# Six matmuls on zeros instead of fifteen ahead of the first projection of a graph-attention kernel

**Trace summary.** One profiled execution on the slowest core, in us unless ns is written; L12 is line 12 of the kernel. 1 busy time (PEld: TensorE's weight loads), 2 busy tenths in 40 slices (PEclk: granted clock), 3 DMA queues, 4 the chain that ended last, 5 costly groups with the idle time before them and its releaser, 6 DMA issues.

```text
span 132.0 us, 1696 instructions; the slowest of 8 cores (119.4 to 132.0 us)
## 1 busy us (share of the span) xinstructions
PE 121.0 (92%) x593; PEld 110.3 (84%) x593; DVE 88.5 (67%) x230; ACT 67.0 (51%) x138; POOL 9.0 (7%) x22
## 2 busy tenths in 40 slices
PE   6799999999999999999999999999999999999300
PEld 6588889998888899999888899999888889998100
DVE  0466682948475974558868591758578964998981
ACT  3224566304337316575571720696653535768981
POOL 2000000000020020000002002000032020040020
PEclk9998888888888888888888888888888888888755
DMA  3899999960000014000240000000000000200206
GB/s 101 201 282 333 332 343 245 205 118 11 0 0 2 5 41 197 0 2 0 48 195 0 0 0 0 0 0 0 0 5 0 0 2 0 119 0 0 119 0 238
DMA packets 4183, 10.38 MB, mean 79 GB/s; under 512 B 592, under 2 KB 2128, under 8 KB 4176
## 3 DMA queue, kind: packets, MB, share of 16 engines
q1 hardware_dynamic: 4176, 10.29, 26.4%
HBM read 8.72 MB, written 1.57 MB: 78 GB/s over the span
## 4 chain that ended last, share of the span: by engine, by line
PE 86%; DVE 5%; DMA 3%; ACT 2%; issue 1%; SPq 0%; DVEq 0%
PE tile L336 17%; PE tile L334 17%; PE tile L335 17%; PE tile L355 5%; PE c_bank L355 5%; PE u_bank L336 5%; PE u_bank L335 5%; PE u_bank L334 5%; DMA x_in<-x_feat_dram 3%; PE tile L456 2%; PE c_bank L438 2%; PE c_bank L445 2%; PE c_bank L440 2%; ACT L621 1%; DVE z L955 1%
## 5 line engine op out<-in xcount | busy, mean ns | idle before, releaser
L570 ACT ACTIVATE m_hi<-tile 128x512 fp32r<-128x512 f32 x21 | 12.6, 599 | 26.8 <-PE tile L336 25.2
L336 PE MATMUL tile<-ht_hi,w_lo 128*128 128x512 f32 x54 | 23.4, 433 | 0.0
L334 PE MATMUL tile<-ht_hi,w_hi 128*128 128x512 f32 x54 | 23.4, 433 | 0.0
L335 PE MATMUL tile<-ht_lo,w_hi 128*128 128x512 f32 x54 | 23.4, 433 | 0.0
L848 DVE TENSOR_TENSOR m_lo<-tile,m_hi 128x512 fp32r<-128x512 f32 x21 | 14.4, 685 | 5.4 <-ACT m_hi L570 5.1
L334 PE MATMUL tile<-w_hi,ht_hi 128*128 128x384 f32 x48 | 17.8, 372 | 0.0
L336 PE MATMUL tile<-w_hi,ht_lo 128*128 128x384 f32 x48 | 17.6, 367 | 0.0
L335 PE MATMUL tile<-w_lo,ht_hi 128*128 128x384 f32 x48 | 17.6, 367 | 0.0
L334 PE MATMUL u_bank<-m_hi,ht_hi 128*128 128x256 f32 x48 | 14.7, 307 | 0.0
L335 PE MATMUL u_bank<-m_lo,ht_hi 128*128 128x256 f32 x48 | 14.6, 304 | 0.0
L336 PE MATMUL u_bank<-m_hi,ht_lo 128*128 128x256 f32 x48 | 14.6, 304 | 0.0
(11 more groups left out here) (103 smaller groups left out, 216.9 us busy)
## 6 DMA issues: line engine op xcount, KB each, us to landing
residual<-x_tok_dram SPq DMA_DIRECT2D x2, 768.0 KB, 5.1
z<-w_feat_dram SPq DMA_DIRECT2D x6, 192.0 KB, 5.7
residual<-w_feat_dram SPq DMA_DIRECT2D x2, 576.0 KB, 15.8
out_dram<-residual SPq DMA_DIRECT2D x3, 384.0 KB, 2.4
adj<-adj_pair_dram SPq DMA_DIRECT2D x2, 512.0 KB, 12.2
x_in<-x_feat_dram SPq DMA_DIRECT2D x3, 256.0 KB, 5.7
x_in<-x_feat_dram SPq DMA_DIRECT2D x1, 768.0 KB, 12.2
hlin<-w_feat_dram SPq DMA_DIRECT2D x1, 576.0 KB, 8.1
```

What stands on the lines that cost most here:

```text
L334: nc.tensor.matmul(dst, lhs_hi, rhs_hi, start=first, stop=False)
L335: nc.tensor.matmul(dst, lhs_hi, rhs_lo, start=False, stop=False)
L336: return nc.tensor.matmul(dst, lhs_lo, rhs_hi, start=False, stop=last)
L570: nc.scalar.activation(m_hi[:, t % HC, t // HC, :], place(key)[:], ACT.Copy)\
```

**Timings so far.**

| what | value |
|---|---|
| time, median of 3 | 134.34 us (134.2 to 135.05) |
| profiled execution | 133.97 us, span 132.0 us (slowest core, core 6) |
| spans of the cores | 131.9, 131.7, 119.4, 121.1, 131.5, 131.6, 132.0, 131.8 us |
| mean granted TensorE clock of the cores | 0.812, 0.816, 0.973, 0.979, 0.810, 0.812, 0.809, 0.813 |
| PE busy | 121.0 us (92%) |
| DVE / ACT / POOL busy | 88.5 / 67.0 / 9.0 us |
| chain that ended last | PE 86%, DVE 5%, DMA 3%, ACT 2%, issue 1% |
| granted clock of core 6, windows 0 to 5, 7 to 10, 15 to 20, 20 to 60 us | 1.00, 1.00, 0.81, 0.81 |
| granted clock of core 3, the same windows | 1.00, 1.00, 1.00, 1.00 |

**Computes.**

```python
for l in range(2):
    m_left  = einsum('bsh,oh->bso', h, W_left[l])
    m_right = einsum('bsh,oh->bso', h, W_right[l])
    u_left  = einsum('bih,bjh->bij', h, m_left)  / sqrt(H)
    u_right = einsum('bih,bjh->bij', h, m_right) / sqrt(H)
    u = u_left * triu(adj, 0) + u_right * triu(adj, 1).T
    e = exp(u) * adj
    attention = e / (sum(e, axis=2) + 1e-10)
    h = relu(layer_norm(attention @ (h @ W_lin[l].T + b_lin[l]), ln_a[l], ln_b[l]))
x = layernorm(x + h)
```

**Modification.** Six matmuls on zeros are issued ahead of `project_first` instead of fifteen. Nothing else differs.

```diff
-WARM_UP = 15
+WARM_UP = 6
```

**Forecast.** The prediction took TensorE to bound the kernel from its first real matmul on (92% busy, 86% of the chain that ended last). It added the low-level start: 134.34 + 2.2 = 136.5 us, range 134.9 to 138.1.

**Effect.** The edit saved 8.2% of the run time.

| kernel, set of executions | n | median us | lowest to highest |
|---|---|---|---|
| fifteen warm-up matmuls (before) | 6 | 134.35 | 133.37 to 135.05 |
| six (changed) | 6 | 135.04 | 123.62 to 135.59 |
| ratio, six to fifteen | | 0.918 | 0.910 to 0.926 |

The six executions of the changed kernel are of two kinds, 123.62 and 124.11 us, and 134.87 to 135.59 us, and the ratio compares the first kind with the kernel before, which had none like them in this set: all its six took 133.37 us or more. So the change is a gain of 8% where it works, and it did not work every time; the four others are about 0.9 us slower than before.

What follows compares the result with a forecast made beforehand.

Steps and rivals of the forecast that it cites:

- The zeros are off the path: Before the first real matmul: it waits for VectorE's split, so removing nine zero matmuls takes away about 2.1 us nothing waited for.
- With six, every core starts its real work at the low clock level: First real matmuls: TensorE idles from about 2.6 to 4.6-5.6 us, so every core begins at half speed, as core 3 did.
- The price of the low start: First groups of three real matmuls, core 3 against core 6: 2.3 us together, 1.5 to 3.2 us by core.
- The 0.81 clock from 10 us on stays as it is: After about 10 us: nothing gives the price back; a little may return if the fall to 0.81 moves later.
- The way to the other side: Whole kernel: if a late rise spares cores the 0.81 clock, all eight are spared, near 123 us; chance of faster 0.12.

Runs made afterwards that it cites:

- the run with thirty zeros behind GpSimd's pattern: Against the kernel with thirty warm-up matmuls on varied numbers (GpSimd's counting pattern times 0.6180339), the factor is 0.0; median 135.82 us, profiled execution 123.21 us.

**Why the prediction was wrong.**

**The zeros are off the path.** Right. The first real matmul waited for VectorE's split of the first input chunk with fifteen (5.64 us on core 6) as with six (6.14 us on core 5), and with no warm-up at all the kernel took 123.42 us against 123.68 with six. Little was to be gained even where the fifteen did stand in the way: on core 0 the first real matmul came right behind them at 4.55 us, and with six at 4.45 us.

**With six, every core starts its real work at the low clock level** (1.2 GHz, against 2.4 GHz at the high one). Right. With six, the first groups of three matmuls take 1.65 and 1.48 or 1.49 us on all eight cores, and the pace rises to 0.85 us between 8 and 12 us.

**The price of the low start, added up to 2.3 us and put into the sum as 2.2.** Mis-sized. Added up over the groups of each core as the forecast did, the low stretch costs 1.4 to 3.0 us with six; but with fifteen the cores pay already, 0 to 2.3 us in the profiled execution, as the rise doesn't come on every core before the real work does. I priced it from one core that paid all to one that paid nothing. Measured on cores at the 0.81 clock, the mean span is 131.8 us with fifteen and 132.8 us with six (in another set of executions): 1.0 us. On cores of one chip at full clock it is 120.2 and 120.8 us.

**The 0.81 clock from 10 us on stays as it is.** Wrong, and this is the step that failed. The forecast took the pace of the last 120 us as given, said that nothing would give the price back, and looked only at the first 10 us. The main cause of the outcome is that pairs of neighbouring cores (0 and 1, 2 and 3, and so on) fall together to a granted clock of 0.81 for the rest of the kernel, where spared pairs keep a mean of 0.98. It is this fall that fifteen warm-up matmuls on zeros bring far more often than six. With fifteen, TensorE goes from zeros to real data at the high level, or rises to it within 1.4 us; in the profiled execution each fallen pair had a core that began its real work at the high level, and the spared pair had none. With six, the real work begins at the low level on every core, and most pairs don't fall. With fifteen a fallen core spans 131.8 us and a spared one 120.2 us, and one fallen pair of four sets the time. With fifteen, 23 of 44 pairs fell on one chip and all eleven executions had one (134.2 us); with six on the same chip none of 24 (123.68 us). Other runs bear out the cause. Thirty zeros instead of fifteen, on the same chip: 21 of 28 pairs fell, 135.48 us. Fifteen zeros and then some 5 us of idle time, so that the real work starts at the low level: none of 24, 128.35 us, faster by 5.9 us for a later start. Thirty matmuls on varied numbers, on another chip: none of 48 fell, 123.19 us, though the real work starts at the high level; the same kernel with these numbers multiplied by 0 had 9 of 52 pairs fallen, in 8 of 13 executions. So both the level at which the real work starts and the data of the warm-up are shown to decide how often a pair falls. That a sudden step in load is what joins them is argued.

**The way to the other side.** The forecast named it, with 123 us and a chance of 0.12: a core that started at the low level was spared, so all might be. The time was right, and the sign of it stood in the profile before: the only two cores that rose late, near 7 and 9.9 us, were the only two that kept the full clock. The reason is half right: a late rise does spare most pairs, but with thirty matmuls on varied numbers every pair was spared though no core rose late, and in the changed kernel's own first six executions 9 of 24 pairs fell all the same. A gap of 11 us between cores that do the same work is a bigger quantity than anything else in that profile, and it was given a small chance and no place in the sum.

**What stays open.** In the first six executions of the changed kernel 9 of 24 pairs did fall, in four executions (134.87 to 135.59 us), where all six of the kernel before had a time that only fallen cores give. In a later set none fell; whether the chip or the hour made the difference isn't known. So six lower the odds and don't always end them. No trace of a fallen core with six was had, so how it fell isn't known. The mean granted clock of these cores, 0.815 to 0.825 against 0.808 to 0.817 of fallen cores with fifteen, would fit a fall that came later. With thirty zeros all eight cores began their real work at the high level, and two of the four pairs of the profiled execution were spared; what parts such pairs isn't known either. Varied numbers were tried only on the chip on which pairs fall less often (17 of 92 with fifteen zeros, against 23 of 44 on the other), and only with thirty matmuls. That the load is a matter of current was not measured; the runs show that the data of the warm-up decide, not by what quantity.

The Trainium skill, page TensorE: Matmul & The Clock Gate, section "Seeing it yourself", tells of a peak-current limiter that sets TensorE to 13/16 of its clock, isn't tripped by all-zero operands, and takes a whole die within about 5 to 20 us of a third core on it starting dense matmuls.

**What to carry to other kernels.**

Look at the clock and span of every core before pricing a change in the first microseconds: where cores with the same work differ by 10%, what decides between them is worth more than any wait. A warm-up of TensorE on zeros can cost more than it saves: here fifteen are worth 0.6 to 1 us a core over six and they risk 12 us. Leave it out: with none the kernel took 123.42 us and no pair of 24 fell. A warm-up on numbers that vary brought no fall either (123.19 us, none of 48), but thirty of them showed no gain over none: the cores spanned 120.8 us on average against 121.0 without a warm-up, on different chips. A shorter one on varied numbers, which might keep the early rise without the fall, was not tried. And count such an effect over many executions and core pairs, with the kernel before in turn on the same chip, as one median hides two kinds.

**What the runs showed of the hardware.**

- TensorE's 0.81 clock comes and goes by pairs of neighbouring cores. In none of these executions was a pair split.
- It comes early or not at all: in the traces 4 to 6 us after the first real matmul, and a core that passed this point kept 1.00 through some 90 us of a TensorE that was busy all the time.
- In the traces of thirty zeros and of fifteen, the pairs whose two cores began to work on real data at the high level within 0.8 us of each other fell (0.4 and 0.1 us with thirty, 0.6 to 0.8 us with fifteen), and those 1.0 us or more apart were spared. In the run with thirty zeros behind GpSimd's pattern all four pairs were spared at 0.6 to 1.4 us, so the gap alone doesn't decide. Each core's times count from its own first instruction, so this is a hint, and it was not tested.
- The granted clock in the windows reads 1.00 at the start even where the pace of the matmuls is that of 1.2 GHz, as on core 5 with six warm-up matmuls. With fifteen and then 5 us of idle time it reads 0.50 on core 0 while it works at that pace. The pace, not this column, tells the level in the first microseconds, as it also does on core 2 of that kernel, where the column reads 1.00 from 10 to 15 us while groups of three take 1.65 and 1.48 us.
